# A graph kernel on one core: the main loop of 21 units written out as straight code, with constants in its waits

## What was changed

The loop of `hybrid_steps` goes. Its 21 units are written out in all five engine programs, as the first two and the last already were, so that every step number is a Python constant: waits compare with constants, and dynamic slices have fixed starts. Each step's work, its order and its buffers stay as they are. The path for unordered inputs keeps its loop.

```diff
-FIRST_PEELED = 2
-UNITS = 3
...
-    assert (NU - FIRST_PEELED - 1) % UNITS == 0 and NU >= FIRST_PEELED + 2 and NL <= 512 and NPE % 4 == 0 and NQU % SLOTS == 0 and JT == 2 * SLOTS and F == P
+    assert NL <= 512 and NPE % 4 == 0 and NQU % SLOTS == 0 and JT == 2 * SLOTS and F == P
...
             for k in (-2, -1):
                 step(0, k)
-            for u in range(FIRST_PEELED):
+            for u in range(NU - 1):
                 for k in range(U):
                     step(u, k)
-            with eng.Fori(0, (NU - FIRST_PEELED - 1) // UNITS) as turn:
-                for v in range(UNITS):
-                    for k in range(U):
-                        step(turn * UNITS + (FIRST_PEELED + v), k)
             for c in range((NU - 1) * U, max(NCH + 2, LAST_DENSE + EXTRA + 3)):
                 step(c // U, c % U)
```

## What the kernel has to compute

```python
def shifted_softplus(x):
    return jax.nn.softplus(x) - LOG2
idx_i = pair_indices[0]      # src
idx_j = pair_indices[1]      # dst, ordered
x = atomic_embedding @ W_in
W_ij = shifted_softplus(f_ij @ W_f1 + b_f1) @ W_f2 + b_f2
W_ij = W_ij * f_ij_cutoff
x_ij = x[idx_j] * W_ij
out = jax.ops.segment_sum(x_ij, idx_i, num_segments=N_ATOMS)
return shifted_softplus(out @ W_o1 + b_o1) @ W_o2 + b_o2
...
h = jnp.maximum(_layernorm(x, axis=-1), 0.0)
x = x + _L0_gnn_ref(h, edge_index, edge_attr_20, edge_weight1, ...)
```

## Baseline

| what | value |
|---|---|
| time, median of 3 | 2509.57 us (2508.12 to 2512.11) |
| profiled execution's own time | 2508.86 us |
| its span in the trace | 2507.0 us |
| TensorE matmul busy | 2220.2 us, 89% |
| GpSimd busy | 1918.1 us, 77% |
| VectorE busy | 1849.8 us, 74% |
| ScalarE busy | 1753.6 us, 70% |
| instruction queues (q8, q14) | 4.93 MB, 0.7% of 16 DMA engines |

### One profiled run, no edit

One profiled execution on the slowest core, in us unless ns is written; L12 is line 12 of the kernel. 1 busy time (PEld: TensorE's weight loads), 2 busy tenths in 40 slices (PEclk: granted clock), 3 DMA queues, 4 the chain that ended last, 5 costly groups with the idle time before them and its releaser, 6 DMA issues.

```text
span 2507.0 us, 67480 instructions
## 1 busy us (share of the span) xinstructions
PE 2220.2 (89%) x16881; PEld 1445.3 (58%) x17076; DVE 1849.8 (74%) x4064; ACT 1753.6 (70%) x4175; POOL 1918.1 (77%) x1231
## 2 busy tenths in 40 slices
PE   3368999999999999999999999999999999999935
PEld 2245666665666566665666566665666566666614
DVE  7557777777777777777777677777777777777748
ACT  1057777777777777777777677777777777778803
POOL 1048888888888878888888788888888788888853
PEclk8579999999999999999999999999999999999968
DMA  9545566665666556565666556666666666666575
GB/s 318 167 88 96 96 94 94 98 96 89 97 97 95 91 91 94 93 99 92 93 95 99 90 88 97 95 94 95 94 95 94 96 94 92 96 98 96 82 160 169
DMA packets 403747, 263.15 MB, mean 105 GB/s; under 512 B 41851, under 2 KB 397390, under 8 KB 403307
## 3 DMA queue, kind: packets, MB, share of 16 engines
q0 software_dynamic: 170976, 80.61, 34.1%
q1 hardware_dynamic: 231119, 177.20, 26.2%
q10 hardware_dynamic: 1212, 0.42, 0.1%
HBM read 154.02 MB, written 104.04 MB: 103 GB/s over the span
## 4 chain that ended last, share of the span: by engine, by line
PE 67%; issue 9%; DVE 7%; DMA 7%; POOL 4%; ACT 4%; SPq 1%; DVEq 1%; ACTq 0%; POOLq 0%
PE ps L1267 19%; PE ps L1286 15%; PE ps L1246 10%; PE ps L1253 8%; PE ps L1239 8%; DMA acc<-region,target 5%; PE ps L1317 4%; POOL acc L598 4%; DVE region L1046 2%; ACT region L717 2%; DMA region<-in_x_dram 1%; PE ps L1244 1%; ACT region L708 1%; SPq L480 1%; PE ps L1215 0%
## 5 line engine op out<-in xcount | busy, mean ns | idle before, releaser
L598 POOL DMA_INDIRECT acc<-region,target x1180 | 1875.8, 1590 | 509.0 <-issue 271.6
L1267 PE MATMUL ps<-region 128*128 128x386 bf16 x3072 | 663.2, 337 | 60.3 <-ACT region L717 57.0
L717 ACT ACTIVATE region<-ps 128x386 bf16<-128x386 f32 x768 | 380.0, 495 | 267.2 <-PE ps L1267 227.0
L1286 PE MATMUL ps<-region 64*128 64x392 bf16 x4608 | 455.4, 331 | 35.5 <-DVE region L1046 20.7
L1267 PEld LDWEIGHTS ps<-region 128*128 128x128 bf16 x3072 | 255.3, 97 | 344.9 <-issue 130.1
L741 ACT ACTIVATE region<-ps,cut_col 128x128 f32<-128x128 f32 x1564 | 439.0, 362 | 0.0
L1246 PE MATMUL ps<-w_f,region 128*128 128x128 f32 x3128 | 417.9, 277 | 12.1 <-issue 1.1
L1246 PEld LDWEIGHTS ps<-w_f,region 128*128 128x128 f32 x3128 | 416.5, 194 | 11.4
L987 DVE TENSOR_SCALAR moved<-region,weight_limit,spare_row 128x4 f32<-128x4 f32 x295 | 94.1, 319 | 396.9 <-ACT region L708 352.0
L699 ACT ACTIVATE region<-ps,bf 128x512 f32<-128x512 f32 x391 | 268.6, 687 | 100.1 <-PE ps L1239 53.9
L1253 PE MATMUL ps<-region 128*128 128x129 f32 x2360 | 319.0, 277 | 19.6 <-issue 17.6
(11 more groups left out here) (123 smaller groups left out, 1715.7 us busy)
## 6 DMA issues: line engine op xcount, KB each, us to landing
dst_b<-dst_rows SPq DMA_DIRECT2D x391, 128.0 KB
src_b<-src_rows SPq DMA_DIRECT2D x295, 128.0 KB
xwin<-xw_parts SPq DMA_DIRECT2D x391, 63.0 KB
acc<-region,target POOLq DMA_INDIRECT x1180
attrT<-in_edge_attr_dram SPq DMA_DIRECT2D x782, 20.0 KB
acc<-region SPq DMA_DIRECT2D x20, 640.0 KB, 7.9
region<-acc SPq DMA_DIRECT2D x64, 192.0 KB, 3.5
xw_parts<-parts SPq DMA_DIRECT2D x36, 256.0 KB, 3.6
```

The lines of the kernel that those rows point to most:

```text
L598: nc.gpsimd.indirect_dma_start(out=acc[t], out_offset=bass.IndirectOffsetOnAxis(ap=target[:, slot, t:t + 1], axis=0), in_=summed[:, slot, ...
L717: nc.scalar.activation(binned[:, h, j, :], binned_ps[:, 0:PC], ACT.Copy).then_inc(s_binned, 1)
L1267: ins = MM(binned_ps[:, 0:PC], place[:, h % 2, t, j * P:(j + 1) * P], payload_high[:, h % 2, t, :], start=(t == 0), stop=(t == T - 1))
L1286: ins = MM(ps[6 + r][:, 0:NL], binned[rows, slot, j, part * F:(part + 1) * F], in_node[rows, i, slot, :], start=(d == every[0] and part == ...
```

## Forecast, written ahead of the run

The prediction took GpSimd's scatters, one per 1.875 us, to bound the main stage. Getting back 20 to 25 us of its starvation at turn ends, perhaps a little more from register arithmetic, gave 2486 us, range 2470 to 2503 us.

## Timing with the edit

The edit saved 0.95% of the run time.

| | before | after |
|---|---|---|
| time, median of 4 | 2508.85 us (2503.29 to 2512.11) | 2483.13 us (2481.19 to 2485.82) |
| span of the profiled execution | 2507.0 us | 2483.9 us |
| instructions | 67480 | 57645 |
| instruction queues (q8 + q14) | 2.64 + 2.29 = 4.93 MB | 2.34 + 1.43 = 3.77 MB |
| first to last start of the scatters | 153.7 to 2412.6: 2258.9 us | 154.8 to 2392.0: 2237.2 us |

The ratio is 0.9905, with a 95% interval of 0.9884 to 0.9926: 25.7 us faster by the medians. 21.7 us of the 23.1 us between the two spans lie between the first and the last scatter.

What follows compares the result with a forecast made beforehand.

Steps and rivals of the forecast that it cites:

- GpSimd sets the pace: Main stage: GpSimd runs one scatter per 1.875 us, TensorE close behind; constants in waits should not shorten its 0.31 us gap.
- The sum: GpSimd's target starvation beyond its first wait, 26.6 us in 14 waits, about 3.8 us per turn; 20 to 25 us back.
- The stall passes on: TensorE's halt at a turn's end, 17.6 us in 7, reaches GpSimd: 155 scatters instead of 160 at 700 to 1000 us.
- A little more from the register arithmetic that goes: ScalarE and VectorE lose their register arithmetic, which may add a little gain, capped by GpSimd's pace; no size given.
- Instruction traffic would hardly change: Instruction fetch: traffic hardly changes, because the loop's long body seems to be fetched anew on each turn.
- The other side, stalls in straight code: Fetch falls behind 2 to 3 us on one engine every 20 or so chunks: about 2530 us; slower by over 0.2%: 0.08.

## Review

### Why the prediction was right, and where a step of it failed

**The time.** The forecast was 2486 us (2470 to 2503); the kernel took 2483.13 us, against 2508.85 us before, with a ratio of 0.9905 (0.9884 to 0.9926).

**Main cause.** The 25.7 us were lost at the ends of the loop's turns, not step by step to register arithmetic. A kernel with the loop cut to two turns of ten units kept the register values in 320 of 336 steps, 67137 instructions against 67480, and took 2484.02 us, as fast as the one without a loop. A loop of 21 turns of one unit, with the same register work, took 2573.41 us. From two turns to seven an end costs 5.1 us, from seven to 21 it costs 4.6 us. Register work had a part all the same: it kept the computing engines from catching up after an end (below).

**GpSimd sets the pace: held.** The forecast said that the scatters run at one per 1.875 us when nothing holds them up, and that constants do not shorten that. Written out, GpSimd still runs 64 of them in 120 us from 2200 to 2320 us, with 0.31 us of idle time before most, and 159 instead of 155 in the window from 700 to 1000 us.

**The sum: held, a little low.** The forecast took GpSimd's starvation for targets (the node numbers that VectorE writes for each scatter) beyond its first wait, 26.6 us, and expected 20 to 25 us of it back. It fell to 6.6 us, by 20.0 us, and the stretch from the first scatter to the last shrank by 21.7 us (2258.9 to 2237.2 us); the medians moved by 25.7 us. The forecast divided by seven turns, 3.8 us each. Seven turns have six ends between them, and after the first GpSimd stood still for at most 1.1 us at a time; the runs give 4.6 to 5.1 us for a further end.

**"The stall passes on" from TensorE: failed as it was put.** The forecast traced GpSimd's starvation back to TensorE's halt of 2.39 us at a turn's end, 17.6 us in all. With the loop kept on TensorE alone, TensorE still halted for 16.0 us in 7, but GpSimd starved for only 5.2 us and the kernel took 2486.43 us. With 21 turns of one unit TensorE had no such halts of its own, and a further end still cost 4.6 us. With the loop kept on TensorE, ScalarE and VectorE, TensorE halted for 15.7 us, GpSimd starved for 21.9 us and the kernel took 2502.47 us. A loop on GpSimd alone gave 2484.68 us.

What decides is whether the lead comes back, the time by which a chunk's targets are ready before its first scatter. It is some 9 us on average ahead of the first end. The first end takes 4 to 6 us of it in each kernel read, and VectorE's wait there is the same with the loop on TensorE alone as with it on three engines (4.6 and 4.7 us on average). With ScalarE and VectorE written out the lead is back at 8.3 to 9.5 us in the second unit of 16 chunks after each of the six ends. With the loop on them too it is not won back; in the kernel before it stays near 3 us, and after each of the five later ends GpSimd stood still for 2.2 to 6.7 us at a stretch. That the register work of ScalarE and VectorE takes the room to catch up is read from these traces. No kernel had ends on all engines and no register work, and which of the two engines matters more was not separated.

**A little more from the register arithmetic that goes: did not come on top.** The kernel of two turns still has nearly all of it and is not slower by more than the runs scatter (2481.06 to 2486.81 us against 2481.19 to 2485.82 us). The forecast took this work and the ends for two separate terms. By the traces the two belong together: the work costs nothing by itself, but with it the lead that an end takes does not come back.

**Instruction traffic would hardly change: failed.** It fell from 4.93 to 3.77 MB. 9835 instructions went, mostly register arithmetic, and they had been fetched too: the kernel of two turns, which keeps 9492 of them, moves 4.45 MB, 0.68 MB more than the written-out one. The other 0.48 MB lie between two turns and seven. The reason given, that a loop's body is fetched anew on each turn, also holds only for a long body: with 21 turns of one unit the traffic was 3.30 MB for 67662 instructions, and TensorE's queue alone moved 0.48 MB instead of 2.64. Neither moved the time, since these queues hold the DMA engines for 0.7% of the span.

**The other side, stalls in straight code: did not come.** In front of the line where each turn used to begin, the written-out kernel's TensorE has 0.9 us in 3 of "issue" waits where it had halts of 2.3 to 3.4 us, and GpSimd's longest is 0.9 us. The Trainium skill, page "Runtime: NRT & Kernel Launch", section "Instruction fetch mechanics", says that sequential code is streamed while it runs and that the cost of crossing a block is mostly hidden; this trace agrees, with these numbers beside it.

### What to carry to other kernels

When every engine runs the same loop, price the end of a turn by what the pace-setting engine starves for afterwards, not by the halt of one engine: here halts of 2.3 to 3.4 us on TensorE went with 4.6 to 5.1 us of time per further end, and with next to none (2486.43 us) where the other engines were written out. Look at the lead in front of the pace-setting engine before and after an end: a lead that comes back pays for every end, one that does not pays for the first alone. Here two turns, with one end, gave the same as no loop (2484.02 against 2483.13 us), so if code size matters, two turns will do; three or four were not run. Before a loop of one turn is taken as a test of registers, look at its instruction count: its register may have become a constant.

### What the runs showed of the hardware that was not expected

- Register arithmetic and waits on register values added no time by themselves: the kernel of two turns has 9492 more instructions than the written-out one (67137 against 57645) and takes as long, with GpSimd as the slowest engine. But its lead, once down from 8.6 to 3.0 us at its one end, stayed there for nine units; with ScalarE and VectorE written out it was back at 8.5 us in the second.
- A short loop body moved less instruction traffic (3.30 MB) than a long one (4.93 MB) for the same number of instructions. All of the drop was TensorE's (2.64 to 0.48 MB), and TensorE's halts of 2.3 to 3.4 us were gone with it; the ends cost nearly as much, 4.6 against 5.1 us.
- TensorE's granted clock fell in part to its lower level behind three of the six halts at ends before the change (0.64, 0.63 and 0.50 in stretches of 5 us at 590, 870 and 1425 us). The two longest starvations of GpSimd, 6.7 us each, lay behind two of them. With the loop on TensorE alone the clock fell behind all six halts (0.66 to 0.68 in the 5 us from the end of each) and GpSimd starved for 5.2 us in all, so these falls alone are not the cause.
